# Second loop of a graph kernel: radials of four tiles in row halves of the array, bias by one-row matmuls, TensorE drained behind each group

## What was changed

`radial_x` holds four tiles and `radial_y` one. The four tiles of `radial_x` are no longer multiplied over 128 rows: `hidden` holds two of them on partitions 0 to 63 and two on 64 to 127 (ScalarE writes it in two activations, of three and of two tiles), and two copies of the weights, `w2p` and `w2u`, lie on the two halves. Four matmuls of one row each, on partitions 0, 32, 64 and 96, first write the bias into the four banks; then two pairs of 64-row matmuls are added to it. The one tile of `radial_y` stays as it was. The semaphore increments behind sums and turn move from the last matmul to a drain of TensorE.

```diff
@@ -735,7 +735,8 @@
-    X, Y = 3, G - 3
+    X, Y = 4, G - 4
+    PAIRS = X // 2
@@ -753,7 +754,7 @@
-        hidden = ring("hidden", [P, G * P])
+        hidden = ring("hidden", [P, (PAIRS + Y) * P])
@@ -763,13 +764,15 @@
+        w2raw_u, w2u = sbuf("w2raw_u", [P, R]), sbuf("w2u", [P, R])
+        ones4, bias4 = sbuf("ones4", [P, P]), sbuf("bias4", [P, R])
@@ -798,10 +801,14 @@
+            sp.dma_start(w2raw_u[HID:P, :], w2).then_inc(w_landed, 16)
...
+            sp.wait_ge(w_ready, 1)
+            for j in range(X):
+                sp.dma_start(bias4[32 * j:32 * j + 1, :], w2p[HID:HID + 1, :]).then_inc(bias_landed, 16)
...
@@ -856,9 +863,11 @@
...
-                        act.activation(hidden[s][0:HID, :].rearrange("h (j p) -> h j p", p=P), dist[u].rearrange("h (p j) -> h j p", j=G), ACT.Relu, bias=b1c[HID * h:HID * (h + 1), 0:1],
-                                       scale=w1c[HID * h:HID * (h + 1), 0:1]
-                                       ).then_inc(hidden_ready, 1)
+                        for k, tiles_of in enumerate((PAIRS + Y, PAIRS)):
+                            last = act.activation(hidden[s][HID * k:HID * (k + 1), 0:tiles_of * P].rearrange("h (j p) -> h j p", p=P),
+                                                  dist[u].rearrange("h (p j) -> h j p", j=G)[:, k:G:2, :], ACT.Relu,
+                                                  bias=b1c[HID * h:HID * (h + 1), 0:1], scale=w1c[HID * h:HID * (h + 1), 0:1])
+                        last.then_inc(hidden_ready, 1)
@@ -879,20 +888,26 @@
 
         @block.tensor
         def _(pe):
-            pe.wait_ge(w_ready, 1)
-            for h in range(2):
-                pe.sem_inc(radial_ready[h], CREDIT)
+            pe.wait_ge(w_ready, 2)
+            pe.wait_ge(bias_landed, 16 * X)
+            pe.sem_inc(radial_ready[1], CREDIT)
             passes = load_passes(pe, keep)
 
             def radials(g, u):
                 s = SLOT[u]
                 pe.wait_ge(hidden_ready, done(g, u) + CREDIT)
-                for h, (j0, tiles) in enumerate(((0, X), (X, Y))):
-
-                    pe.wait_ge(prods_ready[h], g * U + (u + CREDIT))
-                    for j in range(tiles):
-                        pe.matmul(radial[h][:, j, 0:R], hidden[s][:, (j0 + j) * P:(j0 + j + 1) * P], w2p[:, :], start=True, stop=True)
-                    pe.drain().then_inc(radial_ready[h], 1)
+
+                pe.wait_ge(prods_ready[0], g * U + (u + CREDIT))
+                for j in range(X):
+                    pe.matmul(radial[0][:, j, 0:R], ones4[32 * j:32 * j + 1, :], bias4[32 * j:32 * j + 1, :], start=True, stop=False)
+                for k in range(PAIRS):
+                    pe.matmul(radial[0][:, 2 * k, 0:R], hidden[s][0:HID, k * P:(k + 1) * P], w2p[0:HID, :], start=False, stop=True)
+                    pe.matmul(radial[0][:, 2 * k + 1, 0:R], hidden[s][HID:P, k * P:(k + 1) * P], w2u[HID:P, :], start=False, stop=True)
+                pe.drain().then_inc(radial_ready[0], 1)
+
+                pe.wait_ge(prods_ready[1], g * U + (u + CREDIT))
+                pe.matmul(radial[1][:, 0, 0:R], hidden[s][:, PAIRS * P:], w2p[:, :], start=True, stop=True)
+                pe.drain().then_inc(radial_ready[1], 1)
 
             def sum_edges(g, u):
                 s = SLOT[u]
@@ -901,18 +916,18 @@
                 pe.wait_ge(added, freed(g, u))
                 for j in range(G):
                     for k in range(2):
-                        last = pe.matmul(sums_ps[s][k * WINDOW:(k + 1) * WINDOW, 0:HALF], hot[s][:, j, :],
-                                         prods[s][:, j, MUL + 16 * k:MUL + 16 * (k + 1), :].rearrange("e o i -> e (o i)"),
-                                         start=(j == 0), stop=(j == G - 1))
-                last.then_inc(summed, 1)
+                        pe.matmul(sums_ps[s][k * WINDOW:(k + 1) * WINDOW, 0:HALF], hot[s][:, j, :],
+                                  prods[s][:, j, MUL + 16 * k:MUL + 16 * (k + 1), :].rearrange("e o i -> e (o i)"),
+                                  start=(j == 0), stop=(j == G - 1))
+                pe.drain().then_inc(summed, 1)
 
             def turn(g, u):
                 s = SLOT[u]
                 pe.wait_ge(red_ready, done(g, u))
                 for k in range(2):
-                    last = pe.matmul(sums_ps[s][k * 32:(k + 1) * 32, TURN:TURN + WINDOW], red[s][:, :], ident[:, k * WINDOW:(k + 1) * WINDOW],
-                                     start=True, stop=True)
-                last.then_inc(turned, 1)
+                    pe.matmul(sums_ps[s][k * 32:(k + 1) * 32, TURN:TURN + WINDOW], red[s][:, :], ident[:, k * WINDOW:(k + 1) * WINDOW],
+                              start=True, stop=True)
+                pe.drain().then_inc(turned, 1)
 
             with pe.Fori(0, passes) as p:
                 radials(p * B, 0)
@@ -938,31 +953,38 @@
...
-                dve.memset(hidden[n][HID:P, :], 0.0).then_inc(w_zero, 1)
+                dve.memset(hidden[n][HID:P, PAIRS * P:], 0.0).then_inc(w_zero, 1)
+            dve.memset(ones4[:, :], 1.0)
...
+            parts = [scaled(w2p, w2raw, 0, HID + 1), scaled(w2u, w2raw_u, HID, P)]
+            for _, to, rest in parts:
+                dve.scalar_tensor_tensor(out=to, in0=rest, scalar=k0, in1=to, op0=ALU.mult, op1=ALU.add).then_inc(w_ready, 1)
@@ -1000,7 +1022,7 @@
-                dve.wait_ge(radial_ready[h], done(g, u) + CREDIT)
+                dve.wait_ge(radial_ready[h], done(g, u) + (CREDIT if h else 0))

```

More of the change, by code:

```diff
@@ L771, in tensor_edges @@
         gathers_begun = sem("l1_gathers_begun")
-        step, w_landed, w_zero, w_ready = sem("l1_step"), sem("w_landed"), sem("w_zero"), sem("w_ready")
+        step, w_landed, w_zero, w_ready, bias_landed = sem("l1_step"), sem("w_landed"), sem("w_zero"), sem("w_ready"), sem("l1_bias_landed")
         rows_landed = [sem(f"l1_rows_landed{n}") for n in range(U)]
@@ L838, in _ @@
             act.activation(acc[0:48, 6400:], ident[0:48, 64:65].to_broadcast([48, 6400]), ACT.Copy).then_inc(acc_clear, 1)
-            act.wait_ge(w_landed, 96)
+            act.wait_ge(w_landed, 112)
             act.sem_inc(hidden_ready, CREDIT)
@@ L946, in _ @@
             for n in range(SLOTS):
-                dve.memset(hidden[n][HID:HID + 1, :], 1.0)
+                dve.memset(hidden[n][HID:HID + 1, PAIRS * P:], 1.0)
                 dve.memset(red[n][:, :], 0.0)
                 dve.memset(prods[n][:, :, MUL:2 * MUL, 16:I17], 0.0)
[L950 to L961, removed]
@@ L962, in _, with scaled @@
-            dve.tensor_scalar(pb[:, :, 0:MUL], r11[:, :, :, 2], -k2 / 3.0, None, ALU.mult).then_inc(w_zero, 1)
+            dve.wait_ge(w_landed, 112)
+            def scaled(to, raw, lo, hi):
+                mul2 = lambda at: raw[lo:hi, at:at + 64].rearrange("h (u v) -> h u v", v=MUL)
+                r11 = raw[lo:hi, 192:R].rearrange("h (u v k) -> h u v k", v=MUL, k=3)
+                pa = to[lo:hi, 0:RA].rearrange("h (o i) -> h o i", i=16)
+                pb = to[lo:hi, RA:R].rearrange("h (o i) -> h o i", i=16)
+                dve.tensor_scalar(pa[:, MUL:16, 0:MUL], mul2(0), c00, None, ALU.mult)
+                dve.tensor_scalar(pa[:, MUL:16, MUL:16], mul2(64), c01, None, ALU.mult)
+                dve.tensor_scalar(pa[:, 0:MUL, 0:MUL], mul2(128), c10, None, ALU.mult)
+                dve.tensor_scalar(pa[:, 0:MUL, MUL:16], r11[:, :, :, 2], k2, None, ALU.mult)
+                dve.tensor_scalar(pb[:, :, MUL:16], r11[:, :, :, 1], k1, None, ALU.mult)
+                last = dve.tensor_scalar(pb[:, :, 0:MUL], r11[:, :, :, 2], -k2 / 3.0, None, ALU.mult)
+                return last, pb[:, :, 0:MUL], r11[:, :, :, 0]
@@ L963, in _ @@
+            parts = [scaled(w2p, w2raw, 0, HID + 1), scaled(w2u, w2raw_u, HID, P)]
+            for last, _, _ in parts[1:]:
+                last.then_inc(w_zero, 1)
             dve.wait_ge(w_zero, SLOTS + 2)
-            dve.scalar_tensor_tensor(out=pb[:, :, 0:MUL], in0=r11[:, :, :, 0], scalar=k0, in1=pb[:, :, 0:MUL], op0=ALU.mult,
-                                     op1=ALU.add).then_inc(w_ready, 1)
+            for _, to, rest in parts:
+                dve.scalar_tensor_tensor(out=to, in0=rest, scalar=k0, in1=to, op0=ALU.mult, op1=ALU.add).then_inc(w_ready, 1)
```

## The program it belongs to

```python
# arrays passed to the second layer: features=x, abs_distances=edge_weight, rel_vec=edge_attr_3
R = jax.nn.relu(abs_distances[:, None] @ w1 + b1) @ w2 + b2   # (E, 64) @ (64, 384) + (384,)
Y = spherical_harmonics(rel_vec)
Fj = features[src]
...
acc = acc + _NORM[i] * jnp.einsum('euv,ef,evi,ofi->euo', Rb[..., k], Yf, Fb, C)
...
out = out.at[dst].add(msg)
```

## Where the time went without the edit

| | |
|---|---|
| median of 3 runs | 8275.82 us (8275.12 to 8276.6) |
| profiled execution | 8275.5 us, span 8273.7 us |
| TensorE matmuls busy | 6531.0 us (79% of the span) |
| TensorE weight loads busy | 3414.5 us (41%) |
| VectorE busy | 5861.6 us (71%) |
| ScalarE busy | 2714.5 us (33%) |
| GpSimd busy | 5908.4 us (71%) |

### One profiled run, no edit

One profiled execution on the slowest core, in us unless ns is written; L12 is line 12 of the kernel. 1 busy time (PEld: TensorE's weight loads), 2 busy tenths in 40 slices (PEclk: granted clock), 3 DMA queues, 4 the chain that ended last, 5 costly groups with the idle time before them and its releaser, 6 DMA issues. The chain is left out here.

```text
span 8273.7 us, 123454 instructions
## 1 busy us (share of the span) xinstructions
PE 6531.0 (79%) x30415; PEld 3414.5 (41%) x30415; DVE 5861.6 (71%) x14948; ACT 2714.5 (33%) x6811; POOL 5908.4 (71%) x6257
## 2 busy tenths in 40 slices
PE   6666666666566666666799999999999999999998
PEld 3333333333333333333455554555555454545555
DVE  5444444444444444444899999999999999999998
ACT  1111011111110111111555555555555555555554
POOL 7777777777777777776666666666666666666664
PEclk8777777777777777777899999999999999999999
DMA  2111111111111111111322222222222222222222
GB/s 33 16 16 16 16 16 16 16 16 16 16 16 16 16 16 16 16 16 15 78 60 60 62 60 60 60 60 61 60 60 62 61 60 62 60 60 61 60 60 52
DMA packets 640189, 331.75 MB, mean 40 GB/s; under 512 B 522098, under 2 KB 572413, under 8 KB 639919
## 3 DMA queue, kind: packets, MB, share of 16 engines
q0 software_dynamic: 200000, 205.20, 13.7%
q10 hardware_dynamic: 20000, 102.42, 4.6%
q1 hardware_dynamic: 420168, 23.91, 3.5%
HBM read 324.65 MB, written 6.40 MB: 40 GB/s over the span
## 5 line engine op out<-in xcount | busy, mean ns | idle before, releaser
L169 POOL DMA_INDIRECT rows<-table_dram,idx_a x1875 | 1777.2, 948 | 810.7 <-issue 594.9
L169 POOL DMA_INDIRECT rows<-in_x,idx_a x1875 | 1771.5, 945 | 580.4 <-issue 540.4
L472 DVE TENSOR_TENSOR shared<-own_ps,rows 128x1440 f32<-128x1440 f32 x625 | 1034.6, 1655 | 1598.1 <-DMA rows<-in_x,idx_b 1016.9
L595 PE MATMUL sums_all<-shared 128*64 128x289 f32 x6250 | 1757.9, 469 | 189.8 <-issue 189.6
L904 PE MATMUL sums_ps<-prods,hot 128*64 128x272 f32 x12500 | 1570.4, 397 | 174.9 <-issue 174.0
L169 POOL DMA_INDIRECT rows<-table_dram,idx_b x1250 | 1179.4, 943 | 522.3 <-issue 306.9
L169 POOL DMA_INDIRECT rows<-in_x,idx_b x1250 | 1179.5, 944 | 380.9 <-issue 380.9
L614 PE MATMUL msg_ps<-sums,wk 96*33 96x320 f32 x750 | 422.1, 734 | 1256.8 <-DVE acc L481 1256.7
L894 PE MATMUL radial_x<-w2p,hidden 128*128 128x384 f32 x3750 | 1378.9, 504 | 34.1 <-ACT hidden L859 34.1
L682 ACT ACTIVATE flat<-sums_all 64x289 f32<-64x289 f32 x625 | 254.7, 408 | 3378.9 <-PE sums_all L595 3375.7
L904 PEld LDWEIGHTS sums_ps<-prods,hot 128*64 128x64 f32 x12500 | 951.3, 137 | 877.2 <-issue 545.8
(11 more groups left out here) (149 smaller groups left out, 4840.8 us busy)
## 6 DMA issues: line engine op xcount, KB each, us to landing
dist_ab<-in_edge_weight ACTq DMA_DIRECT2D x125, 480.0 KB
dist_ab<-in_edge_weight ACTq DMA_DIRECT2D x125, 320.0 KB
rows<-in_x,idx_a POOLq DMA_INDIRECT x1875
rows<-table_dram,idx_a POOLq DMA_INDIRECT x1875
rows<-in_x,idx_b POOLq DMA_INDIRECT x1250, 2.4
rows<-table_dram,idx_b POOLq DMA_INDIRECT x1250
vec_s<-in_edge_attr SPq DMA_DIRECT2D x126, 37.5 KB
idx_a<-in_src SPq DMA_DIRECT2D x251, 7.5 KB
```

Of the source, the lines that this page charges most:

```text
L169: pool.indirect_dma_start(out=rows[u][:, j, 0:width], out_offset=None, in_=table, in_offset=bass.IndirectOffsetOnAxis(ap=idx[u // 3][:, u ...
L472: dve.tensor_tensor(spread[s][:, :, 0:K].rearrange("e t (k c) -> e t k c", c=C), basis[s].unsqueeze(3).to_broadcast([P, G, 9, C]), rows[u] ...
L595: last = pe.matmul(sums_ps[s][:, 0:K + 1], hot[s][:, j, :], spread[s][:, j, :], start=(j == 0), stop=(j == G - 1))
```

## Expected

TensorE was taken to set the pace in the second loop's 625 units: radial_x +0.20, radial_y -0.65, drains +0.30, net -0.15 us a unit or -94 us, giving 8182 us, range 7980 to 8780.

## On the chip

Slower: a run takes 1.8% more time than it did.

The changed kernel takes 8427.27 us (median of 8 runs, 8425.53 to 8428.47), the kernel before 8275.81 us. The ratio is 1.0183 with a 95% interval of 1.0172 to 1.0194: 151 us slower, where 94 us faster had been forecast.

What follows compares the result with a forecast made beforehand.

Steps and rivals of the forecast that it cites:

- the parts of the row-tiled radials: Second loop, per unit: row parts overlap as column halves do, so radial_x takes 2.40 us (+0.20) and radial_y 0.90 (-0.65).
- The strongest rival: Second loop: two-pass bias matmuls overlap by two only, adding 0.65 us per unit, near 8590 us; slower in all 0.44.
- the price of the two new drains: Behind sums and turn in the second loop: +0.30 us per unit for both, set against existing gaps of 0.08 and 0.33.
- with none: Second loop, kernel before: turn and the next radial_x start with no gap, unlike the groups behind the existing drain gaps.
- VectorE's bound: Second loop: VectorE idles 0.58 us per unit, so at most about 360 us can be won, ending near 7915 us.

## Review

### Why the prediction was wrong

**What was right: the parts of the row-tiled radials.** It was forecast that the rows' halves and quarters would overlap as the column halves do, so that radial_x would take 2.40 us and radial_y 0.90. Measured: 2.42 and 0.91. A tile of 384 columns over all rows costs 0.65 us; four one-row bias matmuls on four quarters cost 0.86 us until the pairs begin, and two pairs of half-row tiles then 1.56. The strongest rival, bias matmuls that overlap by two only, would have made it 3.05 us and did not happen: four of them run at the same time. The Trainium skill ("TensorE: Matmul & The Clock Gate", "Part 3: Packing small matmuls", "Measured speedup vs the span model") has four row tiles of 32 rows at 3.07 times the rate of one by one. This trace agrees: four bias matmuls take 0.86 us where one by one they would take 4 x 0.65 = 2.6, a factor of 3.0.

**What failed: the price of the two new drains.** The prediction took +0.30 us a unit for both, from gaps behind the drains that were already there (0.08 and 0.33 us). Measured: 0.66 us a unit in the trace, and 400 us in the time (8427.27 us with the drains, 8027.21 without, all else equal; 400 / 625 = 0.64 us). The kernel before with the same two drains and nothing else took 8679.57 instead of 8281.92 us, 398 us more. That is the main cause of the slower time: two drains on the engine that sets the pace cost 400 us, where 0.30 x 625 = 188 us were forecast, and the row-tiled radials save some 250 us (8281.92 to 8027.21 without drains), where 0.45 x 625 = 281 us were. The forecast's sum with 0.64 instead of 0.30 and the 4 us by which the second loop starts later gives 8182 + 212 + 4 = about 8400 us. The 29 us that are left to the measured 8427 are 0.05 us a unit; 0.03 of it are radial_x and radial_y, 2.42 and 0.91 where 2.40 and 0.90 were taken.

**Why 0.30 was too little.** First, the two gaps of before, 0.08 and 0.33 us, are 0.41 together, 0.11 more than was taken. Second, the groups behind the new drains did not start "with none" but 0.07 us ahead of the modelled end of the group before, so each drain loses that overlap as well: 0.14 us. Third, the gap behind a drain is no constant. In the changed kernel it is 0.09 us before turn, where the program has one wait, and 0.24 once in five units, where a register instruction is added; 0.33 us before radial_x, where it has a register instruction and two waits; and 0.70 us at the end of each round of five units, where the loop's branch is added. The two dearer cases together make 0.10 us a unit, and the prediction had not counted the loop's end at all. 0.41, 0.14 and 0.10 are the 0.65 measured. Without a drain all of this is done while matmuls already issued still run: the gaps are gone from the kernel without drains, even at the loop's end. With only the drain after turn taken out (8195.13 us) the gap at the loop's end stayed at 0.34 us, since turn's own 0.31 us of matmuls are too short to cover that work. That the sequencer's own instructions fill these gaps is on record in the traces: at the end of a round the loop's instructions, the branch of 207 ns among them, start 0.1 us after the drain's end in the changed kernel, and during the sums, well before turn, in the kernel without drains. The records cover a quarter to a half of a gap; what passes between them the traces do not tell.

**Was it the bias group instead?** Its 0.86 us do eat most of what the pairs save: two pairs for four tiles are 1.56 us instead of 2.6. But that price was in the forecast. And the gap in front of it is not its own: with the bias matmuls left out, 0.33 to 0.36 us still stand behind turn, and 0.70 at the end of a round, and the kernel before with nothing but the two drains has the same gaps (0.33 and 0.70) ahead of its old radial_x. The Trainium skill ("TensorEngine Tiling (Array Packing)", "Key Properties") states that a change of tiling mode drains TensorE. At the places in question the traces show no gap: in the kernel without the two drains turn (column quarters) starts 0.07 us ahead of the modelled end of the sums (column halves), the bias group (row quarters) as much ahead of turn's, and the pairs (row halves) as much ahead of the bias group's. Within one shape the next pass starts 0.16 us ahead (the pairs' passes are 0.48 us long and begin 0.32 us apart), so a cost of up to 0.09 us at each change is not ruled out.

**VectorE's bound held.** The prediction put the floor at VectorE's 0.58 us of idle time a unit, about 7915 us, and no kernel came below it. With the bias left out VectorE is busy 395 of 400 us at 7951.91 us; without the drains it is busy 391 of 400 at 8027.21 us.

### What to carry to other kernels

A drain on the engine that sets the pace cost more here than the emptying of the pipe: all that stands between it and the next matmul, waits, register instructions, the loop's branch, came out of hiding. Price a new drain by the gap behind an old one with as many instructions after it, add the overlap that the next group had, and count the loop's end apart; here two drains in a unit of 6.8 us cost 0.64 us. When a change brings a gain and a side condition together, run each alone: here the tiling was worth -3.1% and the drains +4.8%.

### What the runs showed of the hardware

Four matmuls of one row each, on partitions 0, 32, 64 and 96 into four banks, took 0.93 us together, two passes each; one matmul over all 128 rows with as many columns takes 0.91 us when it stands alone. Two four-byte matmuls on the two halves of the rows started within 0.01 us of each other (6008.51 and 6008.52). The gain and the cost added up (398 and 400 us for the drains on either form of the radials) in the kernels in which TensorE set the pace. TensorE's sequencer worked off the end of the loop (its branch alone takes 207 to 215 ns) during the sums where no drain stood behind sums and turn, and only after the drain where one did.
